# The order on the tensor engine in the second pass of a fused transformer block

## The edit

Only the tensor engine's order in the second pass changes. From step 9 on, `weighted_values` of the chunk before comes first and `scores_t` next, with no expert part between them; all three parts of the step's expert unit follow in one run. In steps 0 to 6 the first scores come before the whole unit, and in step 5, which has two chunks of scores, the second comes after the unit. In step 2 the transposes of `first_step` come ahead of the expert unit. No instruction is added or taken away.

```diff
                 for s in range(ROUND):
                     parts = [(s, part) for part in range(3)] if experts else []
-                    for i in SCORES_AT[s] if attention else ():
+                    if attention and s > TRANSPOSED_FROM:
+                        weighted_values(b, s - TRANSPOSED_FROM - 1)
+                    if attention and s >= TRANSPOSED_FROM:
+                        scores_t(b, s - TRANSPOSED_FROM)
+                    for i in SCORES_AT[s][:1] if attention else ():
                         scores(b, i)
-                        for part in parts[:2]:
-                            experts_part(b - 2, *part)
-                        parts = parts[2:]
-                    if attention and s >= TRANSPOSED_FROM:
-                        i = s - TRANSPOSED_FROM
-                        scores_t(b, i)
-                        for part in parts[:1]:
-                            experts_part(b - 2, *part)
-                        parts = parts[1:]
-                        if i:
-                            weighted_values(b, i - 1)
+                    if first and s == 2:
+                        first_step(b + 1, s, attention, output)
                     for part in parts:
                         experts_part(b - 2, *part)
+                    for i in SCORES_AT[s][1:] if attention else ():
+                        scores(b, i)
                     if experts and s in (0, 1):
                         gates(b - 2, s)
-                    if first:
+                    if first and s != 2:
                         first_step(b + 1, s, attention, output)
```

## The computation

```python
h = _layernorm(x) * (1 + cb) + sb
# second part, on h
n = _rmsnorm(h, gamma1)
q = (n @ Wq + bq).reshape(b, t, H, HD)
kv = ((n @ Wdown + bdown) @ Wup + bup).reshape(b, t, H, 2 * HD)
k, v = jnp.split(kv, 2, axis=-1)
att = softmax(einsum('bthd,btgd->bthg', q, k) / sqrt(HD))
h = h + einsum('bthg,btgd->bthd', att, v).reshape(b, t, D) @ Wo + bo
h2 = _rmsnorm(h, gamma2)
gate = softmax(h2 @ Wg + bg)
combined = einsum('btd,edf,bte->btf', h2, We, gate)
x = x + gb * (h + combined)
```

## Where the time went without the edit

| what | value |
|---|---|
| time, median of 3 runs | 2541.84 us (2539.01 to 2544.13) |
| the profiled execution's own time | 2545.0 us |
| span of the profiled execution | 2543.2 us |
| tensor engine busy (matmuls) | 2106.7 us, 83% |
| vector engine busy | 1603.4 us, 63% |
| scalar engine busy | 1104.7 us, 43% |
| GpSimd busy | 731.7 us, 29% |
| mean granted clock of the tensor engine | 0.878 |

### One profiled run, no edit

The page is one execution under the profiler, slowest core; times in us unless marked ns, Lnnn a source line. Parts: engine busy times, 40 slices in busy tenths (PEclk is TensorE's granted clock), DMA queues, the critical chain, the costliest instruction groups (busy, mean ns, idle before and its releaser), DMA issues.

```text
span 2543.2 us, 38697 instructions
## 1 busy us (share of the span) xinstructions
PE 2106.7 (83%) x14332; PEld 1439.0 (57%) x14332; DVE 1603.4 (63%) x3271; ACT 1104.7 (43%) x2194; POOL 731.7 (29%) x764
## 2 busy tenths in 40 slices
PE   3789999999999999995146888888888888888886
PEld 2556666666666666653134655665655565665664
DVE  5557777666666776664535566666766665766552
ACT  0234444444444544442124454444544444544432
POOL 2112222222222222212001144334344333434345
PEclk8789999999999999988556789999888898988997
DMA  2455555555555555552366556666446566545621
GB/s 56 59 86 89 92 92 85 94 84 87 82 78 91 86 86 91 95 86 47 86 85 93 82 97 100 96 115 90 90 93 105 84 113 115 77 93 94 95 55 36
DMA packets 206029, 219.85 MB, mean 86 GB/s; under 512 B 38969, under 2 KB 145849, under 8 KB 205841
## 3 DMA queue, kind: packets, MB, share of 16 engines
q1 hardware_dynamic: 196880, 208.47, 50.8%
q10 hardware_dynamic: 8960, 8.91, 1.3%
HBM read 56.25 MB, written 25.26 MB: 32 GB/s over the span
## 4 chain that ended last, share of the span: by engine, by line
PE 20%; DMA 12%; DVE 10%; SPq 3%; ACT 3%; issue 2%; POOL 1%; POOLq 0%; ACTq 0%; DVEq 0%
DMA q_fin<-max_rows 11%; PE ps L1454 9%; PE ps L91 5%; SPq L862 2%; PE ps L1324 2%; DVE xf L964 2%; PE ps L1354 2%; DVE acc L1044 1%; DVE neg_max L1052 1%; PE ps L1304 1%; PE ps L1340 1%; DMA mod_bc<-mod_scratch 1%; SPq L870 1%; DVE xf L958 1%; DVE hn L945 1%
## 5 line engine op out<-in xcount | busy, mean ns | idle before, releaser
L346 DVE TENSOR_REDUCE neg_max<-ps 128x1 f32<-128x512 f32 (+3 forms) x704 | 440.9, 631 | 329.6 <-PE ps L479 326.6
L418 ACT ACTIVATE probs<-ps 128x512 f32<-128x512 f32 (+1 forms) x704 | 387.3, 559 | 538.4 <-PE ps L479 524.1
L479 PE MATMUL ps<-mask_b,ident_b 128*128 128x128 bf16 (+2 forms) x1408 | 369.4, 262 | 0.0
L491 PE MATMUL ps<-k_st,q_st 96*128 96x512 f32 (+3 forms) x1024 | 338.8, 383 | 27.6 <-DVE neg_max L346 13.4
L504 PE MATMUL ps<-q_st,k_st 97*128 97x512 f32 (+3 forms) x1024 | 350.2, 394 | 4.1 <-DMA q_st<-neg_max_t 3.1
L1454 PE MATMUL ps<-we_hi,h_hi 128*128 128x512 f32 x512 | 243.6, 476 | 35.3 <-DVE acc L1044 35.2
L491 PEld LDWEIGHTS ps<-k_st,q_st 96*128 96x128 f32 x1024 | 183.3, 202 | 130.3 <-DVE neg_max L346 78.3
L1168 ACT ACTIVATE probs<-ps 128x512 f32<-128x512 f32 x256 | 138.8, 596 | 265.2 <-PE ps L1354 265.2
L1454 PE MATMUL ps<-we_hi,h_lo 128*128 128x512 f32 x512 | 233.1, 455 | 0.0
L479 PEld LDWEIGHTS ps<-mask_b,ident_b 128*128 128x128 bf16 x1408 | 140.8, 100 | 163.1 <-issue 101.6
L1253 POOL TENSOR_TENSOR res<-res,scaled 128x256 f32<-128x256 f32 x192 | 142.7, 743 | 312.2 <-ACT scaled L1211 302.9
(11 more groups left out here) (194 smaller groups left out, 4257.2 us busy)
## 6 DMA issues: line engine op xcount, KB each, us to landing
q_st<-e_hi SPq DMA_DIRECT2D x128, 128.0 KB, 4.4
k_st<-e_hi SPq DMA_DIRECT2D x128, 128.0 KB, 5.6
q_stage<-q_hi SPq DMA_DIRECT2D x64, 256.0 KB, 6.8
k_stage<-t_hi SPq DMA_DIRECT2D x64, 256.0 KB, 15.2
shared<-shared SPq DMA_DIRECT2D x128, 128.0 KB, 3.7
x_in<-in_L_attn_x_dram ACTq DMA_DIRECT2D x16, 512.0 KB, 3.9
k_st<-e_lo SPq DMA_DIRECT2D x64, 128.0 KB, 5.0
q_st<-e_lo SPq DMA_DIRECT2D x64, 128.0 KB, 5.4
```

The lines of the kernel that those rows point to most:

```text
L346: dve.tensor_reduce(neg_max[:, width - 1, 4 * g + h:4 * g + h + heads], ps[:, S_BANK + s % 2, 0:heads * width * P] .rearrange("p (h n) -> ...
L418: act.activation(probs[:, first:first + heads * width * P], ps[:, ST_BANK + n % 2, 0:heads * width * P], ACT.Exp, scale=SCALE) \
L479: return pe.matmul(dst.rearrange("p (h n) -> p h n", h=heads)[:, :, first:first + P], ident_b[:, :], mask_b[:, which:which + 1, :].broadca ...
L491: pe.matmul(dst[:, k * n:(k + 1) * n], q_st[0:KS_ROWS, 4 * g + h + k, qb * P:n], k_st[0:KS_ROWS, 4 * g + h + k, 0:n], start=k == 0, stop=F ...
```

## Measured

Run time stayed within half a per cent, down by 0.36%.

The kernel after takes 2531.06 us (median of 20 runs, 2521.50 to 2541.55) against 2540.97 us (20 runs) of the kernel before: ratio 0.9964, 95% interval 0.9950 to 0.9978. The profiled execution of after took 2521.50 us, the lowest of its 20. Its second pass begins 8.5 us earlier than the one of before (first transposes of the pass at 1246.0 and 1254.5 us), though the first passes are the same; so the two traces are compared round by round, not by their spans.

A forecast was written before the change was run, and what follows sets the result against it. Second-pass rounds of about 75 us were taken as bound by a loop of DMA queue, vector engine and tensor engine; 0.5 us (step 5) plus 0.4 (step 12) over some 14 rounds gave 12 us, so 2530 us, range 2507 to 2545.

The forecast's parts named there:

- step 5: Second pass: whole expert unit before scores 6 covers the wait for maxima, 0.7 us; about 0.5 us a round reaches the keys.
- the other steps from 9 on: Steps 9 to 14: fewer matrix shape changes and earlier exponentials shorten them, but both later stops grow; little reaches the end.
- step 12: Values 3 fit into the wait for maxima, and the vector engine's copy need not wait 0.70 us; 0.4 us a round.
- longer stops with a lower clock: Steps 12 to 1: longer stops lower the tensor engine's clock, delayed unit 2 holds the vector engine; 0.6 us a round, 2550 us.
- Step 2: The 2.1 us stop for acc stays: hn is ready when acc is, so transposes only trade places with the unit.

## Review

### Why the prediction was right, and which of its steps were wrong

The prediction said 2530 us (2507 to 2545), likely faster; the kernel takes 2531.06 us. That the sum came out so close is luck, since two wrong terms cancelled: a gain that it counted, in step 5, is a cost of 0.54 to 0.57%, and the other steps from 9 on, from which it let little reach the end, gain 0.54%.

**Main cause: step 12.** In step 12 the multiplication of probabilities with values for chunk 3 now runs while the tensor engine would wait for the row maxima, instead of after them. The vector engine's stretch from the loaded x to the centring, on the loop that sets the round, fell from 9.91 to 8.88 us, since neither its copy of outputs nor its use of expert unit 12 has to wait as long. The prediction saw the copy's stop, 0.7 us in the round it read and 0.5 us in the mean, but not that the expert unit behind the values held the vector engine for another 1.19 us, which fell to 0.56. Two runs show that this is the cause: with step 12 alone changed the kernel takes 0.9978 of the time before; with step 12 alone put back in the changed kernel it takes 1.0034 instead of 0.9964. With step 12 alone put back, the rest of the change together gained nothing. The prediction counted 0.4 us a round for the step. Alone it took 4.5 us off the kernel, 0.3 us for each of the 14 rounds that the prediction counted, so that its size was about right although one of its two stops was missed.

**The step that failed: step 5.** The prediction let the expert unit cover the wait for maxima between the two chunks of scores, and took the 0.5 us by which the next keys are made earlier for 0.5 us off the round. It read that wait as 0.7 us from a mean over 34 stops, one of them of 8.1 us and outside the full rounds; that a full round has 0.74 us there, in two stops, is luck. The keys are made 0.56 us earlier (6.80 to 6.24 us between the first products of steps 4 and 5), but the maxima do not land earlier. The queries, made in steps 3 and 4, go into the DMA queue ahead of the keys, and from their issue to the step that needs the maxima it takes 29.7 us in every kernel run here, with the keys early or late. The term is not zero but negative: with step 5 put back alone the kernel takes 0.9907 of the time before instead of 0.9964, 2518.14 us. The stretch in which the tensor engine waits for the maxima became half a microsecond longer, and the clock in the steps after it was lower: in two kernels that differ in step 5 alone, both with the old step 2, these steps took 9.2 us against 10.4 us. The prediction had named longer stops with a lower clock as the way to a slower time, and the traces fit that; step 5's order took back more than half of what the rest of the change is worth. That it costs 0.57% beside the new steps 8 to 15 is shown. Without them no such cost is seen: with steps 0 to 7 alone changed the kernel takes 1.0000 of the time before (0.9978 to 1.0021). That the cost comes through the clock is argued.

**A term put at almost nothing: the other steps from 9 on.** The prediction had these steps shorter, but the stops behind them longer by what they gain. The steps did get shorter. Timeline of PE before, two steps and the output product:

```profile
1767.40 0.86 PE L1340 MATMUL ps<-q_fin,k_fin 57*128 57x128 f32 x8
...
1770.56 0.86 PE L1340 MATMUL ps<-q_fin,k_fin 57*128 57x128 f32 x8
...
1775.16 0.36 PE L91 MATMUL ps<-wo_hi,o_hi 128*128 128x256 f32 x1 [1.38 <-issue]
```

and after:

```profile
1750.60 0.66 PE L1340 MATMUL ps<-q_fin,k_fin 57*128 57x128 f32 x8
...
1753.35 0.66 PE L1340 MATMUL ps<-q_fin,k_fin 57*128 57x128 f32 x8
1755.85 0.65 PE L1354 MATMUL ps<-probs,v_aug 128*32 128x128 f32 x16 [0.25 <-DVE shared L1075]
...
1760.73 0.36 PE L91 MATMUL ps<-wo_hi,o_hi 128*128 128x256 f32 x1 [2.06 <-issue]
```

A step takes 2.75 us instead of 3.16: the matmuls of one shape stand together, and `scores_t` is no longer stretched from 0.66 to 0.86 us by a wait for exponentials. The page "TensorEngine Tiling (Array Packing)" of the Trainium skill says under "Key Properties" that a change of tiling mode drains the engine; the trace agrees, an expert matmul behind scores starts the next one 0.34 us later and one behind its like 0.23 us. But the stretch from step 8 to the output product is 12.9 us in both kernels. The output product waits longer, 2.06 us instead of 1.38, and the values now wait for a copy. Only then comes the stop for the maxima. So the steps up to the maxima end no earlier, as predicted, and yet there is a gain: with the whole of steps 8 to 15 changed, and steps 0 to 7 as before, the kernel takes 0.9924 of the time before, with step 12 alone 0.9978. In the traces of these two the wait ahead of the output product is the longer one in the first, and the clock is low in the output product, 0.71 instead of 0.96 up to the end of the stop for the maxima. That stretch lasts 5.8 to 5.9 us in both, so the low clock costs nothing there; the idle time in it is 1.5 us instead of 2.9, and the steps behind it run at 0.91 instead of 0.81, in 9.2 instead of 10.8 us. The gain of 0.54% is shown; that it comes by where the low clock falls is argued from these traces. Without step 12 these steps gained nothing: beside the new steps 0 to 7 the kernel takes 1.0034 of the time before with them and 1.0000 without.

**Step 2 came out as predicted.** The transposes only change places with the unit: the stop is 2.0 us for the normalized sample (hn) instead of 2.1 us for the vector engine to empty the experts' bank (acc). Putting it back moves the time by less than its interval.

### What to carry to other kernels

When an engine has a long stop that another engine sets, put ahead of it whatever is ready and others wait for: here one such move took 1.0 us a round out of the vector engine's loop, and without it the rest of the change gained nothing. Before counting an earlier transfer as a gain, look at what is ahead of it in its queue, and measure from that to the arrival; if the stretch stays the same however early yours comes, the gain is a longer stop. A reordering made of several parts should be timed part by part, and in more than one combination: this one held a part worth more than the whole (0.76% for steps 8 to 15) and a part that cost 0.57% beside it and showed no cost without it.

### What the runs showed of the hardware

A transfer that was issued half a microsecond earlier, behind others in its queue, landed no earlier: 15.7 us after its issue instead of 15.3. The order that made it earlier cost 0.54 to 0.57% beside the new steps 8 to 15. The stretch after the tensor engine's stop had one of several lengths by the granted clock in it, 8.4 us at 1.00, 9.8 us at 0.83, 10.8 to 11.0 us at 0.72 to 0.74. Two traces that differ in the order of work in step 5, half a round earlier, had the first of these lengths in six of 12 rounds and in none.
